# A recommender tower: one more wave of embedding tables looked up by one-hot matmuls in place of gathers, and the gathers' release points

## The chip, the cores and the metric

One core of a Trainium2 chip runs the whole program. The metric is the device time of one execution in microseconds; the kernel before takes 683.83 us, the median of 3 runs (682.86 to 684.26).

## The reference

40 categorical fields, 2048 samples. Each field's id picks a row of 32 floats from the field's table (tables of 1000, 1250, 12500 or 125000 rows). Every pair of fields gives one number through its own 32x32 matrix, and a three-layer perceptron follows:

```
e = stack([tbl_f[ids[:, f]] for f in range(40)], axis=1)        # 2048 x 40 x 32
z[b, p] = sum_de  e[b, i(p), d] * M[p, d, e] * e[b, j(p), e]    # 780 pairs
h = relu(concat([z, dense_ctx]) @ W_top1 + b_top1)              # 796 -> 512
h = relu(h @ W_top2 + b_top2)                                   # 512 -> 256
y = h @ W_top3                                                  # 256 -> 1
```

## The kernel before, in words

**Blocks and steps.** The 2048 samples go through in 8 blocks (0 to 7) of 256, and a block has 25 steps (0 to 24). Embeddings lie transposed, features on partitions and samples on columns, in `xcols`, which has a half for even and one for odd blocks; four fields fill the 128 partitions (quarters of 32). In a step TensorE does, in this order: `multiply` (L736), which writes two slots of pairs into two pairs of PSUM banks `Y` and signals each pair with `s_y`; the items that a plan written at build time puts into the step (`ITEMS`); `add_up` (L755) of the step before, which sums the products that VectorE has made of the step before; and `mlp` (L781), a few matmuls of the perceptron of the block before, two pieces a step in steps 0 to 16 mostly, one piece in steps 17 to 24. Block 0 has no `mlp`. `Y` has three pairs of banks, so TensorE's second pair of a step waits for VectorE's first product of the step before, and `add_up` waits for both.

**VectorE** makes in each step two products of 128x1024 (L1001; L987, or L991 and L993 in steps with diagonal slots), and behind them the one-hot matrices (L970) that the plan has put into this step (`HOT_AT`). It runs them strictly in that order. A product waits for TensorE's pair of banks.

**Two ways to an embedding.** A *cold* wave is four fields gathered by GpSimd: one indirect DMA for each field and half block of 128 samples (L618), into one of 8 row buffers, then turned by TensorE (item "turn", L663) and copied into `xcols` by ScalarE. A *hot* wave is four fields with small tables that lie in SBUF, split into three bf16 parts: VectorE compares the ids, spread over 125 partitions, with a counter and so makes a one-hot matrix for each *place* (8 places for a table of 1000 rows, 10 for 1250), and TensorE multiplies it with the three parts of the tables (item "hot" in two halves, L710): 12 matmuls of 256 columns a place where all four fields take part. Before, waves 0, 1 and 2 (12 fields, 26 places) are hot in every block; block 0 gathers the other 28 in 10 partial waves, blocks 1 to 7 gather them in 7 full waves (56 gathers, 7 turns a block). The hot items of block n stand in block n-1.

**One-hot instructions.** Fields of one wave whose tables have the same number of places share an instruction (`spans`): one of 125x1024 a place in waves 0 and 1, two of 125x512 in wave 2, whose last two places need one only. 16 one-hot places lie in a ring.

**What sets the order.** `items()` places turns and hot halves by their due steps; `hot_steps()` places the one-hots. It counts TensorE's and VectorE's work in each step (units of 10 ns) and adds a place as early as this keeps VectorE no further behind than `LATE`; where it counts VectorE as behind, it waits until the step before the place is used:

```
behind = max(behind, 0) + PRODUCTS - tensor_work(s)
...
    if behind + work > LATE and used[v] > s + 1 or v >= hot_count(1) and s < SPREAD_BY:
        break
```

In block 0, without `mlp`, a step counts 238 for VectorE's products and 208 for TensorE beside its items, so `behind` grows there and is only worked off in later blocks, whatever TensorE really waits. `gather_steps()` gives each gather a moment in thirds of a step; GpSimd waits at a third for `s_y` or for VectorE's `s_prod`.

**Loads.** SyncE issues, in an order of its own with waits for `s_y`: tables of waves 0 and 2, matrices (`mats`), the spread ids of the next blocks (one broadcast a hot wave, L535), the dense features and the perceptron's weights (L564 to L569, steps 10 to 23 of block 0; the first `mlp` waits for all of them). ScalarE and VectorE split the tables into parts in turns (`cast` L849, `rest` L956).

Of the kernel before, what the change touches and what calls it, by code (L numbers as in the profile page):

```python
# [48 lines left out]
TAB = sum(PER.values()) * D  # L49
WAVE_TAB = [(TAB_AT[wave[0]], TAB_AT[wave[-1]] + PER[wave[-1]] * D) for wave in HOT]  # L50


ORDER = [5, 4, 7, 6, 3, 2, 8, 9, 0, 1]
COLD_FIRST = [[f for f in range(GF * g, GF * g + GF) if f not in HOT_FIELDS] for g in ORDER]
# [115 lines left out]
SPREAD_BY = SPREAD_AT + 3  # L170
DENSE_AT, W1_AT, W2_AT = 8, range(10, 24, 2), 23
W_DMAS = ZT + 4
# [23 lines left out]

LANDED, PER_STEP = 10, 2.4

GATHER_EVERY, LANDS_IN = 0.43, 2.5
FREE_WAVES = 3  # L200
# [4 lines left out]
def items():  # L205
# [77 lines left out]
def hot_slot(n, i, t):  # L283

    return hot_count(n) + sum(PLACES[k] for k in hot(n) if k < i) + t

# [90 lines left out]

def runs(fields):

    out = []  # L380
    for f in sorted(fields, key=lambda f: f % GF):
        g, q = divmod(f, GF)
        if out and out[-1][0] == g and out[-1][2] == D * q and out[-1][1] in (0, 2 * D):
            out[-1] = (g, out[-1][1], D * (q + 1))
        else:
            out.append((g, D * q, D * (q + 1)))
    return out


def tower(nc, ids, dense, tables, m_wide, w1, b1, w2, b2, w3, out):  # L390
    ctx = ExitStack()
    with ctx:
# [5 lines left out]

        with nc.sbuf_tensor("tab", [HP, TAB], F32) as tab:
# [109 lines left out]

        casts = [(0, 0), (1, 0), (0, 1), (1, 1), (0, 2), (1, 2), (2, 0), (2, 1), (2, 2)]  # L510
        rests = [(0, 0), (1, 0), (0, 1), (1, 1), (2, 0), (2, 1)]

        def load_tables(engine, i):
            for f in HOT[i]:
                src = tables[f].rearrange("(p t) d -> p (t d)", p=HP)
                for p0, p1 in TAB_ROWS:
                    engine.dma_start(tab[p0:p1, TAB_AT[f]:TAB_AT[f] + PER[f] * D], src[p0:p1, :]).then_inc(s_tab[i], DMA)

        @block.sync
        def _(sp):  # L520
# [27 lines left out]
            for w in range(NS):  # L548
# [31 lines left out]
        def _(pool):  # L580
# [18 lines left out]
            def gather(n, j):  # L599
# [5 lines left out]
                for i, f in enumerate(cold(n)[j]):  # L605
                    q = f % GF
# [24 lines left out]
        def _(pe):  # L631
# [24 lines left out]
            def turn(n, j):  # L656
# [3 lines left out]
                pe.wait_ge(s_rows[slot], landed(n, j))  # L660
                full = {f % GF for f in cold(n)[j]} == set(range(GF))
                for t in range(BT if full else 0):
                    last = pe.transpose(stage(at)[:, t * P:(t + 1) * P], rows[:, slot, t, :], ident[:, :])  # L663
                for t in range(0 if full else BT):
                    for f in cold(n)[j]:
                        q = f % GF
                        last = pe.matmul(stage(at)[D * q:D * (q + 1), t * P:(t + 1) * P], rows[:, slot, t, D * q:D * (q + 1)],  # L667
                                         ident[:, :], start=True, stop=True, skip_group_check=True)
# [144 lines left out]
            pe.wait_ge(s_idh, 1)  # L813
            for i in range(len(HOT)):
# [5 lines left out]
            pe.wait_ge(s_spread, len(HOT))  # L820
            for n in range(NB):
# [20 lines left out]
        def _(act):  # L842
            def cast(i, part):
# [73 lines left out]
            for n in range(NB):  # L917
                for w in range(NS):
# [169 lines left out]
```

## Time and profile before

| | |
|---|---|
| median of 3 runs | 683.83 us (682.86 to 684.26) |
| the profiled execution | 683.17 us, span from first to last instruction 681.4 us |
| mean granted TensorE clock | 0.997 of full speed |
| busy share of the span | PE 97%, PEld 59%, DVE 85%, ACT 26%, POOL 64% |
| gathers | 448 indirect DMAs, 965 ns each on POOL |

PE is TensorE's matmuls, PEld its weight loads, DVE VectorE, ACT ScalarE, POOL GpSimd, SP SyncE. Busy shares are means over the span. A matmul of 32-bit floats shows as two instructions. The chain of waits is followed back from the last instruction; for each piece it has a start, a length and what ran. Block 1 begins near 109 us, block 2 near 190 us, and the next ones every 80 us; the last 23 us are the tail.

### The profile page before, as it was taken

The numbers are of one execution on the slowest core, as the hardware profiler recorded it, in microseconds if no ns is written. First come the engines' busy times: TensorE is split into PE (matmuls) and PEld (weight loads), VectorE is DVE, ScalarE is ACT, GpSimd is POOL, SyncE is SP. The second block draws the span as 40 slices with busy tenths as digits, with TensorE's granted clock in tenths as the row PEclk, the third lists the DMA queues.
The fourth block names the chain that finished last, engine by engine and source line by source line (L and its number), as shares of the span: only waits on it lengthen the run. The fifth ranks groups of instructions, "written<-read, shape, count | busy, mean of one in ns | idle before, by whom it ended". The sixth has DMA issues, their size and how long they took to land.

```text
span 681.4 us, 25912 instructions
## 1 busy us (share of the span) xinstructions
PE 658.0 (97%) x11708; PEld 403.0 (59%) x11708; DVE 576.2 (85%) x751; ACT 180.0 (26%) x438; POOL 433.9 (64%) x462
## 2 busy tenths in 40 slices
PE   6589999999999999999999999999999999999998
PEld 5355555556655566556665566555665566555556
DVE  6779997889999999878997899988998788788870
ACT  6621223211332133212241223221242023402012
POOL 7777777777777776777667766677667776620000
PEclk9999999999999999999999999999999999999999
DMA  5233325001020110200020000210001100100000
GB/s 141 59 101 76 109 65 156 15 15 16 16 63 15 15 17 13 64 15 14 14 61 16 15 14 14 61 16 15 13 14 16 15 15 14 15 7 2 2 2 1
DMA packets 27016, 22.62 MB, mean 33 GB/s; under 512 B 11113, under 2 KB 23193, under 8 KB 26905
## 3 DMA queue, kind: packets, MB, share of 16 engines
q0 software_dynamic: 14336, 7.37, 7.4%
q1 hardware_dynamic: 11954, 13.08, 6.5%
q8 instruction: 93, 1.52, 0.9%
q10 hardware_dynamic: 616, 0.51, 0.3%
q14 instruction: 17, 0.14, 0.1%
HBM read 20.87 MB, written 0.05 MB: 31 GB/s over the span
## 4 chain that ended last, share of the span: by engine, by line
PE 86%; DVE 6%; POOL 4%; issue 2%; DMA 2%; ACT 0%; DVEq 0%; ACTq 0%; POOLq 0%
PE Y L736 29%; PE ZH L755 27%; PE ZH L781 16%; PE ZH L710 8%; POOL rows L618 4%; DVE prod L1001 3%; PE ZH L663 3%; DVE one L970 2%; PE Y L790 1%; DMA rows<-tbl,idx 1%; PE Y L799 1%; PE ZH L790 0%; DVE prod L993 0%; DMA idx<-ids 0%; PE ZH L667 0%
## 5 line engine op out<-in xcount | busy, mean ns | idle before, releaser
L618 POOL DMA_INDIRECT rows<-tbl,idx x448 | 432.5, 965 | 166.6 <-issue 98.2
L1001 DVE TENSOR_TENSOR prod<-Y,xcols 128x1024 f32<-128x1024 f32 x336 | 395.3, 1219 | 67.6 <-PE Y L736 65.4
L736 PE MATMUL Y<-xcols,mats 32*128 32x256 f32 (+1 forms) x3712 | 234.5, 397 | 3.2 <-ACT xcols L859 3.1
L755 PE MATMUL ZH<-prod,sel 128*32 128x256 f32 x3200 | 221.0, 385 | 0.8 <-DVE prod L993 0.6
L736 PEld LDWEIGHTS Y<-xcols,mats 32*128 32x128 f32 (+1 forms) x3712 | 151.2, 170 | 87.2 <-issue 78.1
L859 ACT ACTIVATE xcols<-ZH 32x256 f32<-32x256 f32 (+3 forms) x219 | 82.5, 377 | 264.5 <-PE ZH L710 138.8
L755 PEld LDWEIGHTS ZH<-prod,sel 128*32 128x32 f32 x3200 | 90.1, 109 | 77.6 <-issue 29.1
L781 PE MATMUL ZH<-z,w_sb 128*32 128x256 f32 x1568 | 105.1, 379 | 0.0
L970 DVE TENSOR_SCALAR one<-idb,count 125x512 bf16<-125x512 f16 (+1 forms) x272 | 101.8, 429 | 2.9 <-ACT idb L869 2.7
L882 ACT ACTIVATE z<-ZH 128x256 f32<-128x256 f32 x56 | 21.5, 384 | 212.4 <-PE ZH L781 188.3
L710 PE MATMUL ZH<-one,parts 125*32 125x256 bf16 x2208 | 73.3, 274 | 2.6 <-DVE one L970 2.4
L781 PEld LDWEIGHTS ZH<-z,w_sb 128*32 128x32 f32 x1568 | 51.1, 110 | 33.5
L710 PEld LDWEIGHTS ZH<-one,parts 125*32 125x32 bf16 x2208 | 55.2, 96 | 23.6 <-DVE one L970 12.4
L781 PE MATMUL ZH<-h,w_sb 128*32 128x256 f32 (+1 forms) x476 | 43.8, 379 | 0.0
L991 DVE TENSOR_TENSOR prod<-Y,xcols 128x512 f32<-128x512 f32 x48 | 32.9, 686 | 6.2 <-PE Y L736 5.4
L993 DVE TENSOR_TENSOR prod<-Y,xcols 128x512 f32<-128x512 f32 x48 | 32.7, 681 | 0.0
L781 PEld LDWEIGHTS ZH<-h,w_sb 128*32 128x32 f32 (+1 forms) x476 | 17.8, 108 | 11.8
L663 PE MATMUL ZH<-ident,rows 128*128 128x128 f32 x102 | 22.3, 300 | 1.1 <-DMA rows<-tbl,idx 1.1
L987 DVE TENSOR_TENSOR prod<-Y,xcols 128x1024 f32<-128x1024 f32 x16 | 18.8, 1219 | 3.6 <-PE Y L736 3.6
L663 PEld LDWEIGHTS ZH<-ident,rows 128*128 128x128 f32 x102 | 10.2, 141 | 18.5 <-issue 18.5
L875 ACT ACTIVATE xcols<-xcols 64x256 f32<-64x256 f32 x40 | 16.6, 414 | 0.8
L876 ACT ACTIVATE xcols<-xcols 64x256 f32<-64x256 f32 x40 | 16.5, 413 | 0.5
(48 smaller groups left out, 135.8 us busy)
## 6 DMA issues: line engine op xcount, KB each, us to landing
rows<-tbl,idx POOLq DMA_INDIRECT x448, 2.4
idb<-ids_turned SPq DMA_DIRECT2D x21, 256.0 KB
mats<-m_wide SPq DMA_DIRECT2D x16, 192.0 KB, 2.4
w_sb<-w SPq DMA_DIRECT2D x7, 256.0 KB
tab<-tbl SPq DMA_DIRECT2D x6, 112.0 KB
w_sb<-w SPq DMA_DIRECT2D x1, 512.0 KB
tab<-tbl ACTq DMA_DIRECT2D x4, 112.0 KB
mats<-m_wide SPq DMA_DIRECT2D x5, 64.0 KB
```

The lines of the kernel that those rows point to most:

```text
L618: pool.indirect_dma_start(out=rows[:, slot, t, D * q:D * (q + 1)], out_offset=None, in_=tables[f], in_offset=bass.IndirectOffsetOnAxis(ap= ...
L663: last = pe.transpose(stage(at)[:, t * P:(t + 1) * P], rows[:, slot, t, :], ident[:, :])
L710: last = pe.matmul(stage(at)[D * q:D * (q + 1), :], parts[:, part, c:c + D], one[:, v % HOT_RING, q, :], start=t == 0 and part == 0, stop= ...
L736: last = pe.matmul(Y[p0:p1, bank, cols], mats[D * r:D * (r + 1), u * P + p0:u * P + p1], xcols[D * r:D * (r + 1), n % 2, UNITS[u][1], :], ...
L755: last = pe.matmul(Z[D * q:D * (q + 1), :], sel[:, GF * (SPAN - 1 - o):GF * (SPAN - 1 - o) + 32], prod[:, (2 * s + bank_of(k, q) // 2) % P ...
L781: last = pe.matmul(L[c:c + m, :], w[:, c:c + m], x, start=False, stop=k == MLP_STEPS[j] - 1, skip_group_check=True)
L859: last = act.activation(xcols[p0:p1, n % 2, g, :], stage(PASS[what, n, i])[p0:p1, :], ACT.Copy)
L882: act.activation(z[:, n % 2, tile, :], Z, ACT.Copy).then_inc(s_zs, 1)
L970: last = dve.tensor_scalar(one[:, v % HOT_RING, q0:q1, :], idb[0:HP, n % 2, GF * i + q0:GF * i + q1, :], count[per][:, t:t + 1], None, ALU ...
L991: dve.tensor_tensor(prod[:, half, :, 0:BLK], Y[:, pair:pair + 2, 0:BLK], xcols[:, n % 2, G:G + 1, :].to_broadcast([P, 2, BLK]), ALU.mult)
L993: dve.tensor_tensor(prod[:, half, :, BLK:BANK], Y[:, pair:pair + 2, BLK:BANK], xcols[:, n % 2, g:m + 1:m - g, :], ALU.mult).then_inc(s_pro ...
L1001: dve.tensor_tensor(prod[:, half, :, :].rearrange("p b (u c) -> p b u c", c=BLK), Y[:, pair:pair + 2, :].rearrange("p b (u c) -> p b u c", ...
```

## The change

A fourth hot wave (fields 12, 13, 26 and 37, places 10, 8, 10 and 10) is looked up for blocks 1 to 7, in the order of waves 0, 1, 3, 2. Its one-hot instructions are three for each of the first eight places (one for field 12, one for 13, one for 26 and 37 together) and two for each of the last two. Block 0 gathers as before. Blocks 1 to 7 gather six full waves (48 gathers). Two fields change quarter (`MOVED`). The tables of wave 3 are loaded on SyncE's queue in step 4 of block 0, into the space that the perceptron's first weights take later, and are split in steps 6 to 8; the weights wait for that and come one step later. Ids are spread for four waves. GpSimd waits for `s_y` alone, at halves of a step. Three constants of the plan change.

```diff
-HOT = [(20, 21, 18, 23), (16, 25, 30, 15), (36, 33, 38, 11)]
+HOT = [(20, 21, 18, 23), (16, 25, 30, 15), (36, 33, 38, 11), (12, 13, 26, 37)]
+FIRST_HOT = 3
-PER = {f: 10 if f in (38, 11) else 8 for f in HOT_FIELDS}
+PER = {f: 10 if f in (38, 11, 12, 26, 37) else 8 for f in HOT_FIELDS}
...
-COLD = [[28, 17, 22, 19], [24, 29, 26, 31], [12, 13, 14, 27], [8, 9, 10, 35],
-        [32, 37, 34, 39], [0, 1, 2, 3], [4, 5, 6, 7]]
+COLD = [[28, 17, 22, 19], [24, 29, 14, 31], [8, 9, 10, 27], [32, 39, 34, 35], [0, 1, 2, 3], [4, 5, 6, 7]]
+MOVED = {37: 3, 39: 1}
...
-    return (0, 1, 2) if n in ALL_HOT else (0, 1)
+    return tuple(range(FIRST_HOT)) if n == 0 else (0, 1, 3, 2)
...
-DENSE_AT, W1_AT, W2_AT = 8, range(10, 24, 2), 23
+LATE_TAB_AT, LATE_CASTS = 4, (6, 7, 8)
+DENSE_AT, W1_AT, W2_AT = 9, range(11, 25, 2), 24
...
-LANDED, PER_STEP = 10, 2.4
-GATHER_EVERY, LANDS_IN = 0.43, 2.5
+LANDED, PER_STEP = 10, 2.05
+GATHER_EVERY, LANDS_IN = 0.53, 2.5
...
-            return w >= 8 + 4 * which[1] if n == 0 else w >= 15 + 3 * which[1]
+            rank = hot(which[0]).index(which[1])
+            return w >= 8 + 4 * rank if n == 0 else w >= 12 + 3 * rank
...
+                if w == LATE_TAB_AT:
+                    load_tables(sp, FIRST_HOT)
                 if w in W1_AT:
                     t = W1_AT.index(w)
+                    if t == 0:
+                        sp.wait_ge(s_cast, len(casts))
...
                         if start >= 0:
-                            step, third = divmod(int(3 * start), 3)
-                            if third == 0:
-                                pool.wait_ge(s_y, 2 * step + 1)
-                            else:
-                                pool.wait_ge(s_prod, 2 * step + third)
+                            pool.wait_ge(s_y, int(2 * start) + 1)
...
+                    if n == 0 and w in LATE_CASTS:
+                        cast(*casts[9 + LATE_CASTS.index(w)])
...
+                    if n == 0 and w in LATE_CASTS[:2]:
+                        rest(*rests[6 + LATE_CASTS.index(w)])
```

## Rows read from the trace of the kernel before

**Rows 1.** Busy time by stretch: length, engines (instructions), granted clock, DMA share, GB/s.
```profile
79.00:109.00 30.00, 28.65 (x482) 15.94 (x469) 29.20 (x42) 6.58 (x17) 22.68 (x25) 1.00 0.41 101
200.00:300.00 100.00, 99.81 (x1798) 59.92 (x1790) 92.45 (x117) 24.51 (x63) 74.09 (x78) 1.00 0.12 23
600.00:640.00 40.00, 40.00 (x660) 22.75 (x652) 32.85 (x30) 5.52 (x14) 1.32 (x2) 1.00 0.01 3
```

**Rows 2.** Waits: engine, line, what it waited for, us in total, times, longest.
```profile
DVE prod L1001 <- PE Y L736: 65.4, 121, 3.4
PEld ZH L710 <- DVE one L970: 12.4, 38, 0.7
PE Y L736 <- ACT xcols L859: 3.1, 3, 2.0
```

**Rows 3.** SyncE's queue: its longest wait.
```profile
SPq L525 <- PE ZH L755: 474.0, 7, 79.7
```

**Rows 4.** The chain of waits from 200 to 285 us: start, us, what.
```profile
219.24 1.09 PE Y L736 x16
...
222.20 1.09 PE Y L736 x16
...
225.15 1.09 PE Y L736 x16
...
227.67 1.09 PE Y L736 x16
228.76 0.37 PE ZH L663 x2
...
255.38 1.09 PE Y L736 x16
256.47 1.75 PE ZH L710 x60
...
259.52 1.09 PE Y L736 x16
...
263.66 1.09 PE Y L736 x16
```

**Rows 5.** Steps of TensorE while no gather runs: timeline of PE, 607 to 614 us.
```profile
607.36 1.16 PE L736 MATMUL Y<-xcols,mats 32*128 32x256 f32 x16
...
610.31 1.16 PE L736 MATMUL Y<-xcols,mats 32*128 32x256 f32 x16
```

**Rows 6.** Timeline, one step of block 1: TensorE's multiply and VectorE's answer.
```profile
222.13 1.16 PE L736 MATMUL Y<-xcols,mats 32*128 32x256 f32 x16
...
223.31 2.36 DVE L1001 TENSOR_TENSOR prod<-Y,xcols 128x1024 f32<-128x1024 f32 x2 [0.20 <-PE Y L736]
```

**Rows 7.** Timeline of VectorE in block 0: start, us, instructions, wait.
```profile
26.55 1.36 DVE L956 TENSOR_TENSOR tab<-tab,parts 125x1152 f32<-125x1152 f32 x1 [0.52 <-ACT parts L849]
27.83 0.61 DVE L970 TENSOR_SCALAR one<-idb,count 125x512 bf16<-125x512 f16 x2
...
59.95 1.67 DVE L970 TENSOR_SCALAR one<-idb,count 125x1024 bf16<-125x1024 f16 x4
61.53 2.35 DVE L1001 TENSOR_TENSOR prod<-Y,xcols 128x1024 f32<-128x1024 f32 x2
...
79.34 2.35 DVE L987 TENSOR_TENSOR prod<-Y,xcols 128x1024 f32<-128x1024 f32 x2
81.60 3.04 DVE L970 TENSOR_SCALAR one<-idb,count 125x512 bf16<-125x512 f16 x10
84.56 2.34 DVE L1001 TENSOR_TENSOR prod<-Y,xcols 128x1024 f32<-128x1024 f32 x2
86.82 2.55 DVE L970 TENSOR_SCALAR one<-idb,count 125x512 bf16<-125x512 f16 x8
89.30 2.34 DVE L1001 TENSOR_TENSOR prod<-Y,xcols 128x1024 f32<-128x1024 f32 x2
```

**Rows 8.** Groups by line: gathers, xcount, busy us, mean ns, idle before.
```profile
L618 POOL DMA_INDIRECT rows<-tbl,idx x448 | 432.5, 965 | 166.6 <-issue 98.2 <-DVE prod L1001 39.4 <-PE Y L736 19.8
```

**Rows 9.** The chain of waits at the border of blocks 0 and 1.
```profile
107.05 5.76 DMA rows<-tbl,idx
```

More of the change, by code:

```diff
@@ L49, with quarter @@
 TAB = sum(PER.values()) * D
+FIRST_TAB = sum(PER[f] for f in FIRST_FIELDS) * D
 WAVE_TAB = [(TAB_AT[wave[0]], TAB_AT[wave[-1]] + PER[wave[-1]] * D) for wave in HOT]
 ORDER = [5, 4, 7, 6, 3, 2, 8, 9, 0, 1]
-COLD_FIRST = [[f for f in range(GF * g, GF * g + GF) if f not in HOT_FIELDS] for g in ORDER]
-COLD = [[28, 17, 22, 19], [24, 29, 26, 31], [12, 13, 14, 27], [8, 9, 10, 35],
-        [32, 37, 34, 39], [0, 1, 2, 3], [4, 5, 6, 7]]
-ALL_HOT = tuple(range(NB))
+COLD_FIRST = [[f for f in range(GF * g, GF * g + GF) if f not in FIRST_FIELDS] for g in ORDER]
+COLD = [[28, 17, 22, 19], [24, 29, 14, 31], [8, 9, 10, 27], [32, 39, 34, 35], [0, 1, 2, 3], [4, 5, 6, 7]]
+MOVED = {37: 3, 39: 1}
+def quarter(f, n):
+    return MOVED.get(f, f % GF) if n > 0 else f % GF
 def hot(n):
-    return (0, 1, 2) if n in ALL_HOT else (0, 1)
+    return tuple(range(FIRST_HOT)) if n == 0 else (0, 1, 3, 2)
 def cold(n):
-    return COLD_FIRST if n == 0 else COLD if n in ALL_HOT else COLD[:3] + [list(HOT[2])] + COLD[3:]
+    return COLD_FIRST if n == 0 else COLD
 def plan():
@@ L283, in hot_slot @@
 def hot_slot(n, i, t):
-    return hot_count(n) + sum(PLACES[k] for k in hot(n) if k < i) + t
+    return hot_count(n) + sum(PLACES[k] for k in hot(n)[:hot(n).index(i)]) + t
 def hot_count(n):
@@ L375, in gather_steps, with runs @@
     return at
-def runs(fields):
+def runs(fields, n):
     out = []
-    for f in sorted(fields, key=lambda f: f % GF):
+    for f in sorted(fields, key=lambda f: quarter(f, n)):
         g, q = divmod(f, GF)
-        if out and out[-1][0] == g and out[-1][2] == D * q and out[-1][1] in (0, 2 * D):
-            out[-1] = (g, out[-1][1], D * (q + 1))
+        r = quarter(f, n)
+        if q == r and out and out[-1][0] == g and out[-1][3] == D * q and out[-1][1] == out[-1][2] and out[-1][1] in (0, 2 * D):
+            out[-1] = (g, out[-1][1], out[-1][2], D * (q + 1), D * (r + 1))
         else:
-            out.append((g, D * q, D * (q + 1)))
+            out.append((g, D * q, D * r, D * (q + 1), D * (r + 1)))
     return out
@@ L397, in sem @@
             return ctx.enter_context(nc.semaphore(name))
-        with nc.sbuf_tensor("tab", [HP, TAB], F32) as tab:
+        with nc.sbuf_tensor("tab", [HP, FIRST_TAB], F32) as tab:
             pass
@@ L404, in tower @@
         mats = sb("mats", [P, NU * P], F32)
+        with nc.sbuf_tensor("late_tab", [HP, TAB - FIRST_TAB], F32) as late_tab:
+            pass
         w1_sb = sb("w1_sb", [P, ZT, HID1], F32)
@@ L507, in landed, with table @@
             return sum(BT * len(cold(a)[b]) * DMA for a, b in waves[k % RING:k + 1:RING])
-        casts = [(0, 0), (1, 0), (0, 1), (1, 1), (0, 2), (1, 2), (2, 0), (2, 1), (2, 2)]
-        rests = [(0, 0), (1, 0), (0, 1), (1, 1), (2, 0), (2, 1)]
+        casts = [(0, 0), (1, 0), (0, 1), (1, 1), (0, 2), (1, 2), (2, 0), (2, 1), (2, 2), (3, 0), (3, 1), (3, 2)]
+        rests = [(0, 0), (1, 0), (0, 1), (1, 1), (2, 0), (2, 1), (3, 0), (3, 1)]
+        def table(i):
+            c0, c1 = WAVE_TAB[i]
+            return tab[:, c0:c1] if i < FIRST_HOT else late_tab[:, c0 - FIRST_TAB:c1 - FIRST_TAB]
         def load_tables(engine, i):
@@ L516, in load_tables @@
                 for p0, p1 in TAB_ROWS:
-                    engine.dma_start(tab[p0:p1, TAB_AT[f]:TAB_AT[f] + PER[f] * D], src[p0:p1, :]).then_inc(s_tab[i], DMA)
+                    c = TAB_AT[f] - WAVE_TAB[i][0]
+                    engine.dma_start(table(i)[p0:p1, c:c + PER[f] * D], src[p0:p1, :]).then_inc(s_tab[i], DMA)
         @block.sync
@@ L660, in turn @@
                 pe.wait_ge(s_rows[slot], landed(n, j))
-                full = {f % GF for f in cold(n)[j]} == set(range(GF))
+                full = {quarter(f, n) for f in cold(n)[j]} == set(range(GF))
                 for t in range(BT if full else 0):
@@ L813, in _ @@
             pe.wait_ge(s_idh, 1)
-            for i in range(len(HOT)):
+            for i in range(FIRST_HOT):
                 widen(i)
@@ L819, in _ @@
                 fill(*what)
-            pe.wait_ge(s_spread, len(HOT))
+            pe.wait_ge(s_spread, FIRST_HOT)
             for n in range(NB):
@@ L848, in cast @@
                 c0, c1 = WAVE_TAB[i]
-                act.activation(parts[:, part, c0:c1], tab[:, c0:c1], ACT.Copy).then_inc(s_cast, 1)
+                act.activation(parts[:, part, c0:c1], table(i), ACT.Copy).then_inc(s_cast, 1)
             def save_cols(what, n, i):
@@ L857, in save_cols @@
                     act.wait_ge(s_prod, 2 * (n - 1) * NS)
-                for g, p0, p1 in runs(HOT[i] if what == "hot" else cold(n)[i]):
-                    last = act.activation(xcols[p0:p1, n % 2, g, :], stage(PASS[what, n, i])[p0:p1, :], ACT.Copy)
+                for g, p0, r0, p1, r1 in runs(HOT[i] if what == "hot" else cold(n)[i], n):
+                    last = act.activation(xcols[p0:p1, n % 2, g, :], stage(PASS[what, n, i])[r0:r1, :], ACT.Copy)
                 last.then_inc(s_free, 1)
@@ L902, in _ @@
             load_tables(act, 1)
-            for i in range(len(HOT)):
+            for i in range(FIRST_HOT):
                 spread(i)
@@ L943, in ids_fp16 @@
             def ids_fp16():
-                for j, f in enumerate(HOT_FIELDS):
+                for j, f in enumerate(FIRST_FIELDS):
                     last = dve.tensor_copy(idh[:, :, j:j + 1], idx[:, 0:BT, f:f + 1])
@@ L955, in rest @@
                 dve.wait_ge(s_cast, casts.index((i, part)) + 1)
-                dve.tensor_tensor(tab[:, c0:c1], tab[:, c0:c1], parts[:, part, c0:c1], ALU.subtract).then_inc(s_rest, 1)
+                dve.tensor_tensor(table(i), table(i), parts[:, part, c0:c1], ALU.subtract).then_inc(s_rest, 1)
             def one_hot(v):
```

16 lines of the change are left out of this document (9 added, 7 removed).

## The prediction

> **What bounds the kernel now.** I read busy time by stretch first [rows 1]: from 200 to 300 us TensorE (PE) is busy for 99.81 of 100 us at full clock, VectorE (DVE) for 92.45 and GpSimd (POOL) for 74.09; without gathers, from 600 to 640 us, PE is busy for all of 40.00. In the second half of block 0, 79 to 109 us, the order turns: VectorE has 29.20 of 30.00, PE 28.65. The waits agree [rows 2]: VectorE waits for TensorE's banks for 65.4 us in all, TensorE's multiply for ScalarE 3.1, its lookups for one-hots 12.4. So blocks 1 to 7 are bound by TensorE, with some 8 us of VectorE free in each 100, and block 0 from step 15 on by VectorE. GpSimd is not a bound: 56 gathers of 0.965 us and about 0.3 us between two make 70.8 us of an 80 us block [rows 8]. A step with two pieces of the perceptron lasts 222.20 - 219.24 = 2.96 us, with one 227.67 - 225.15 = 2.52 [rows 4], and 2.95 where no gather runs (610.31 - 607.36) [rows 5]: gathers cost TensorE's steps nothing.
>
> **What the change costs TensorE.** A half of five places makes a short step 4.14 us long (259.52 - 255.38), so 1.62 more; the next half, in which two places have only two of four fields, gives the same (263.66 - 259.52) [rows 4]. Wave 3 is two such halves: 3.24 us. A turn of a full wave is 0.37 us [rows 4], and seven disappear. Six of the seven lookups stand in blocks 1 to 6, one in block 0. For blocks 1 to 7: 6 x 3.24 - 7 x 0.37 = +16.8 us. This is on the path, since TensorE has no idle time there to hide it.
>
> **What it costs VectorE.** A place of wave 3 takes three instructions for t < 8 (two of 125x256, one of 125x512) and two after that (one of each): 28 instructions, 18 narrow and 10 of 512. From start to start [rows 7] ten of 512 take 84.56 - 81.60 = 2.96 us, 0.296 each; eight take 2.48 (89.30 - 86.82), four of 1024 take 1.58 (61.53 - 59.95), 0.395 each. No row has 125x256. Above it is bounded by 0.296, below by half of that, 0.148; the step from 1024 to 512 saves 0.10, so half of that again gives 0.246, which I take (it lies by the 512 row). A wave is then 18 x 0.246 + 10 x 0.296 = 7.39 us (5.6 to 8.3). The Trainium skill, page "VectorE: DVE Perf Modes", section on the TRN2 errata, says that each instruction from SBUF pays a fixed cost whatever its size, and finds about 150 cycles of it at 0.96 GHz; by its four elements a cycle a 256-wide one would be (150 + 64) / 0.96 = 223 ns, an estimate, and the sum below 2.9 us lower. By the same formula 512 gives 290 ns, where the row has 296. It speaks against cutting a wave into narrow instructions, as here.
>
> *Block 0.* From step 15 on VectorE sets the pace, so its work comes straight onto the time: 7.39. The table splitting adds two subtractions of 1216 columns in steps 6 and 7; one of 1152 takes 27.83 - 26.55 = 1.28 us from start to start [rows 7], so 2 x 1.35 = 2.7. Below, both could hide where block 0 waits for gathers (0), above they are paid in full. I take the sum, +10.1 us.
>
> *Blocks 1 to 6.* Here the one-hots come in bursts. The plan of `hot_steps()` counts VectorE behind by 728 (7.3 us) at the end of block 0 before, by 1158 after; before, that is gone at the end of block 1 (12), after, the new work lets it shrink only to 816, 488, 394, 254, 173. While it counts so, a place is made only in the step before its use. Worked out from the code, steps 19 to 22 of blocks 1 and 2 hold 15, 13, 10 and 8 one-hot instructions, and the hot halves stand in steps 20 to 23. VectorE is then continuously at work from the first product of step 19, which begins 1.18 us behind TensorE's multiply (223.31 - 222.13) [rows 6]: four pairs of products at 81.60 - 79.34 = 2.26 us [rows 7], 7.39 for wave 3, 2.96 + 2.48 for wave 2; after the last one-hot TensorE has one place (1.62 / 5 = 0.32) and the rest of a short step (2.52 - 1.09 = 1.43). Together 1.18 + 9.04 + 7.39 + 5.44 + 1.75 = 24.8 us for steps 19 to 23. TensorE alone needs 5 x 2.52 + 4 x 1.62 + 0.37 = 19.45. Excess 5.35 a block. In block 3 one place of wave 3 is made earlier: 24.0 against 19.45, 4.6. In blocks 4 to 6 the burst is cut in two: steps 17 to 19 take 1.18 + 2 x 2.26 + 5.03 (two and five places) + 1.75 = 12.5 against 3 x 2.52 + 3.24 + 0.37 = 11.2, steps 20 to 22 take 1.18 + 4.52 + 5.44 + 1.75 = 12.9 against 10.8 to 11.2; 3.3 together. Sum 2 x 5.35 + 4.6 + 3 x 3.3 = 25.2, less 0.8 that block 1 pays before for such a burst of wave 2 (12.9 against 12.1): +24.4 us. Bursts of waves 0 and 1 fit (two pairs of products and 3.16 us of one-hots, about 11.0 us for three steps in which TensorE needs 11).
>
> **What costs nothing.** Eight table loads and one more broadcast a block on SyncE's queue are hidden by its own waiting (474.0 us before the dense loads, which stand behind the broadcasts) [rows 3]; the matrices queued behind the table loads are issued five steps ahead. The weights, a step later, still have about two steps until the first `mlp`; if that cover goes, it is one late transfer, at most what the late gather at the border of blocks 0 and 1 took, 5.76 us [rows 9]. ScalarE's extra split lies in block 0, where it is idle most of the time. The gathers' waits: GpSimd now waits for TensorE's banks, which come before VectorE's products, so no gather is released later in its step; the eight gathers fewer a block free GpSimd, on which nothing waits in blocks 1 to 7. What is saved is bounded by that one late gather, -5.8 us, and the longest loss is as much; I take 0.
>
> **Sum.** 10.1 + 16.8 + 24.4 = +51.3 us on the profiled execution's 683.17 (its span of 681.4 and 1.8 around it): 734.5, taken as 734. The profiled execution lies 0.7 below the median of the runs, which is less than the terms are sure to.
>
> **Rivals.**
> *TensorE's work alone counts.* If the ring of 16 places and the three pairs of banks even out the bursts, only 16.8 and block 0's 10.1 remain: 710 us. For it: over a block VectorE's work (about 71 us + 7.4) still fits into TensorE's 83. Against it: the plan doesn't use the free steps 0 to 10, and at 81.60 [rows 7] products already stand behind a burst. 13%.
> *Rows come late.* With unevenly long steps a gather released by a count of banks may land late, or collide with more broadcasts, as at 107.05, where one took 5.76 us [rows 9]. A wait of 2 to 4 us in each of seven blocks on top: 748 to 762 us. Against it: GpSimd has more room than before. 7%.
> *Faster.* If gathers held the steps, taking away 8 of 56 would pay: the turns (-2.6) and the late gather (-5.8), with the lookups in time that TensorE loses now: 675 us. It decides from the point at which a step without gathers is shorter than one with them; 2.95 against 2.96 [rows 4, 5] says it isn't. 3%.
> *The change does nothing to the path* (the lookups fill TensorE's waits exactly): 683 us. TensorE has 0.2 us of 100 idle. 1%.
>
> **How the numbers follow.** The forecast, bursts included, has 76%. Its own range goes from 722 (narrow instructions at 0.148, so 1.8 less in each of seven waves) to 741, with the 5.8 us of one late transfer to 747. The range of 8 in 10 reaches a little towards the first rival and stops short of the worst of late rows: 714 to 748. Faster by over 0.2% (about what a measurement of this kernel can tell from no change) 3%, within 0.2% 1%, slower 96%.
>
> **What would show it.** Right: 278 places of one-hots in the trace, with blocks 1 and 2 about 8 us longer than before and 6 a little over 6; VectorE busy without a gap over steps 19 to 22 of blocks 1 and 2; TensorE's lookups waiting for one-hots there, far over 12.4 us; POOL with 392 gathers; the narrow one-hot near 0.25 us from start to start. Wrong: block lengths that grow by 2.9 only (the first rival), waits of the turns for rows (the second), steps without items shorter than 2.95 us (the third).

## The result: 731.27 us, 6.9% slower

The changed kernel takes 731.27 us (median of 8 runs, 729.95 to 733.53), the kernel before 684.04 beside it (8 runs, 682.86 to 686.09). The ratio is 1.0687 [1.0667, 1.0708]. The profiled execution took 732.33 with a span of 730.5, so the span grew by 49.1 us. The forecast was 734.

Lines have moved in the changed kernel: L736 is L753 (multiply), L755 is L772 (sums), L710 is L727 (lookups), L663 is L680 (turns), L970 is L989 (one-hots), L1001 is L1020 (products), L956 is L975 (second table parts), L618 is L635 (gathers). Where the tables' load was moved (runs 5 and 9), they are one less.

Busy time by stretch of the changed kernel, columns as in [rows 1]; the first runs from 79 us, as there, to the end of block 0, which comes 13 us later than before:

```profile
79.00:122.00 43.00, 38.98 (x722) 21.84 (x720) 41.30 (x78) 10.96 (x29) 28.66 (x31) 1.00 0.33 84
200.00:300.00 100.00, 97.26 (x1808) 56.74 (x1804) 85.47 (x137) 27.63 (x72) 55.23 (x55) 1.00 0.11 23
```

TensorE loses only 2.74 us of 100 by this view, against 0.19 before, and VectorE's share even fell (85.47 after 92.45). By shares alone the kernel still looks bound by TensorE. The waits show more (engine, line, what it waited for, us in total, times, longest):

```profile
POOL rows L635 <- PE Y L753: 186.4, 157, 4.7
DVE prod L1020 <- PE Y L753: 70.7, 120, 6.6
PEld ZH L727 <- DVE one L989: 37.4, 112, 0.9
PE ZH L727 <- DVE one L989: 7.6, 20, 1.8
```

The weight loads of the lookups wait 37.4 us for one-hots, 12.4 before [rows 2], in 112 waits of at most 0.9. They mostly pass for busy time: the same 60 matmuls take 3.04 us instead of 1.75 (below). GpSimd waits for TensorE's banks, as the change wants it, and VectorE for TensorE still 70.7 (65.4 before): elsewhere in the block than where it is late.

VectorE in steps 19 to 23 of block 2 (timeline: start, us, instructions, wait):

```profile
269.13 2.36 DVE L1020 TENSOR_TENSOR prod<-Y,xcols 128x1024 f32<-128x1024 f32 x2 [0.17 <-PE Y L753]
271.40 3.43 DVE L989 TENSOR_SCALAR one<-idb,count 125x256 bf16<-125x256 f16 x15
274.75 2.34 DVE L1020 TENSOR_TENSOR prod<-Y,xcols 128x1024 f32<-128x1024 f32 x2
277.02 2.96 DVE L989 TENSOR_SCALAR one<-idb,count 125x256 bf16<-125x256 f16 x13
279.89 2.35 DVE L1020 TENSOR_TENSOR prod<-Y,xcols 128x1024 f32<-128x1024 f32 x2
282.16 2.71 DVE L989 TENSOR_SCALAR one<-idb,count 125x512 bf16<-125x512 f16 x10
284.78 2.35 DVE L1020 TENSOR_TENSOR prod<-Y,xcols 128x1024 f32<-128x1024 f32 x2
287.05 2.19 DVE L989 TENSOR_SCALAR one<-idb,count 125x512 bf16<-125x512 f16 x8
289.14 1.22 DVE L1020 TENSOR_TENSOR prod<-Y,xcols 128x1024 f32<-128x1024 f32 x1
```

The 15, 13, 10 and 8 one-hots stand where they were forecast, and from 269.13 on VectorE waits for nothing. (The first two rows of one-hots name one shape of two: 15 are 10 narrow ones and 5 of 512, 13 are 8 and 5.) TensorE's side:

```profile
267.95 1.16 PE L753 MATMUL Y<-xcols,mats 32*128 32x256 f32 x16
...
272.36 3.04 PE L727 MATMUL ZH<-one,parts 125*32 125x256 bf16 x60 [0.36 <-DVE one L989]
...
282.91 2.52 PE L727 MATMUL ZH<-one,parts 125*32 125x256 bf16 x60
...
291.15 1.15 PE L753 MATMUL Y<-xcols,mats 32*64 32x256 f32 x32
```

Five places took 1.75 us before [rows 4]; here 3.04 and 2.52, because each waits for its one-hot. The five steps take 291.15 - 267.95 = 23.2 us. And the chain of waits there (start, us, what), which before held nothing but TensorE in such steps:

```profile
268.02 1.09 PE Y L753 x16
269.13 2.36 DVE prod L1020 x2
271.49 0.80 DVE one L989 x4
272.32 2.51 DVE one L989 x11
274.83 2.26 DVE prod L1020 x2
277.10 0.24 DVE one L989 x2
277.41 1.66 DVE one L989 x7
279.11 1.32 PE ZH L727 x27
```

Block lengths, from the first product of a block to that of the next (the last to the end of the span), in us, with those of the experiments below. Each row is one profiled execution, "time" is the median of the run; the executions of runs 1 and 3 were 4 us longer than their medians:

| | 0 | 1 | 2 | 3 | 4 | 5 | 6 | 7 | time |
|---|---|---|---|---|---|---|---|---|---|
| before | 85.1 | 81.5 | 80.0 | 79.9 | 80.2 | 79.9 | 80.2 | 91.1 | 684.04 |
| after | 98.0 | 86.6 | 87.3 | 86.7 | 86.4 | 85.8 | 84.7 | 91.5 | 731.27 |
| 1 plan | 99.5 | 90.9 | 83.8 | 83.5 | 83.8 | 84.7 | 83.7 | 91.5 | 722.52 |
| 2 few one-hots | 94.6 | 82.9 | 83.6 | 83.5 | 85.1 | 85.2 | 84.6 | 91.5 | 715.10 |
| 3 one part | 101.4 | 86.6 | 87.3 | 86.6 | 86.1 | 87.3 | 84.5 | 91.5 | 732.90 |
| 4 more gathers | 99.1 | 87.0 | 87.7 | 86.6 | 86.5 | 85.9 | 84.7 | 91.5 | 732.97 |
| 5 tables early | 95.3 | 86.6 | 87.4 | 86.6 | 86.4 | 85.8 | 84.7 | 91.5 | 729.59 |
| 6 no second parts | 91.8 | 86.6 | 87.3 | 86.5 | 86.4 | 85.8 | 84.6 | 91.5 | 727.14 |
| 7 plan, before | 86.4 | 79.8 | 80.0 | 79.8 | 80.2 | 79.8 | 80.2 | 91.1 | 682.76 |
| 8 wave 2 in odd blocks | 87.1 | 77.0 | 84.4 | 77.2 | 84.3 | 79.4 | 84.9 | 90.7 | 689.83 |
| 9 three edits | 93.9 | 83.3 | 83.4 | 83.6 | 83.0 | 83.7 | 82.9 | 91.5 | 711.12 |
| 10 wave's order | 95.9 | 85.7 | 84.4 | 83.5 | 83.0 | 83.7 | 82.9 | 91.5 | 715.49 |
| 11 release, before | 85.5 | 80.8 | 80.0 | 79.8 | 80.2 | 79.8 | 80.2 | 91.1 | 683.78 |
| 12 wave 2 not in block 7 | 85.3 | 81.1 | 80.0 | 79.8 | 80.2 | 79.8 | 77.0 | 91.5 | 680.23 |

### The profile page after: what moved, and what is told of

It reads as the page before. It is cut to its first block, busy times and chain, and to the rows that moved or that the text cites. A ratio compares the mean times of both kernels' runs of the same rounds, so it can differ in the third digit from the quotient of the medians.

```text
span 730.5 us, 27636 instructions
## 1 busy us (share of the span) xinstructions
PE 693.9 (95%) x12492; PEld 419.1 (57%) x12492; DVE 617.8 (85%) x953; ACT 183.8 (25%) x441; POOL 391.1 (54%) x406
## 4 chain that ended last, share of the span: by engine, by line
PE 76%; DVE 13%; POOL 4%; issue 3%; ACT 2%; DMA 1%; ACTq 0%; DVEq 0%
PE Y L753 25%; PE ZH L772 23%; PE ZH L798 14%; PE ZH L727 10%; DVE prod L1020 6%; DVE one L989 6%; POOL rows L635 4%; PE ZH L680 2%; ACT xcols L876 2%; PE Y L807 1%; DMA rows<-tbl,idx 1%; PE Y L816 1%; PE ZH L807 0%; DVE late_tab L975 0%; DVE prod L1006 0%
## 5 line engine op out<-in xcount | busy, mean ns | idle before, releaser
L635 POOL DMA_INDIRECT rows<-tbl,idx x392 | 389.6, 994 | 275.2 <-PE Y L753 186.4
L1020 DVE TENSOR_TENSOR prod<-Y,xcols 128x1024 f32<-128x1024 f32 x336 | 395.3, 1219 | 71.0 <-PE Y L753 70.7
L753 PE MATMUL Y<-xcols,mats 32*128 32x256 f32 (+1 forms) x3712 | 235.0, 397 | 4.2 <-ACT xcols L876 4.1
L772 PE MATMUL ZH<-prod,sel 128*32 128x256 f32 x3200 | 223.1, 386 | 3.1 <-ACT h L906 2.2
L753 PEld LDWEIGHTS Y<-xcols,mats 32*128 32x128 f32 (+1 forms) x3712 | 151.6, 170 | 89.0 <-issue 77.7
L989 DVE TENSOR_SCALAR one<-idb,count 125x512 bf16<-125x512 f16 (+2 forms) x468 | 143.0, 375 | 2.9 <-ACT idb L886 2.8
L772 PEld LDWEIGHTS ZH<-prod,sel 128*32 128x32 f32 x3200 | 92.8, 110 | 76.2 <-issue 30.9
L727 PE MATMUL ZH<-one,parts 125*32 125x256 bf16 x3006 | 111.1, 275 | 11.4 <-DVE one L989 7.6
L727 PEld LDWEIGHTS ZH<-one,parts 125*32 125x32 bf16 x3006 | 69.0, 96 | 58.0 <-DVE one L989 37.4
L798 PEld LDWEIGHTS ZH<-h,w_sb 128*32 128x32 f32 (+1 forms) x476 | 18.6, 108 | 11.4
L680 PE MATMUL ZH<-ident,rows 128*128 128x128 f32 x88 | 19.3, 301 | 0.0
L680 PEld LDWEIGHTS ZH<-ident,rows 128*128 128x128 f32 x88 | 8.8, 141 | 15.2 <-issue 15.2
```

Source lines behind the costliest of these rows:

```text
L635: pool.indirect_dma_start(out=rows[:, slot, t, D * q:D * (q + 1)], out_offset=None, in_=tables[f], in_offset=bass.IndirectOffsetOnAxis(ap= ...
L727: last = pe.matmul(stage(at)[D * q:D * (q + 1), :], parts[:, part, c:c + D], one[:, v % HOT_RING, q, :], start=t == 0 and part == 0, stop= ...
L753: last = pe.matmul(Y[p0:p1, bank, cols], mats[D * r:D * (r + 1), u * P + p0:u * P + p1], xcols[D * r:D * (r + 1), n % 2, UNITS[u][1], :], ...
L772: last = pe.matmul(Z[D * q:D * (q + 1), :], sel[:, GF * (SPAN - 1 - o):GF * (SPAN - 1 - o) + 32], prod[:, (2 * s + bank_of(k, q) // 2) % P ...
L798: last = pe.matmul(L[c:c + m, :], w[:, c:c + m], x, start=False, stop=k == MLP_STEPS[j] - 1, skip_group_check=True)
L989: last = dve.tensor_scalar(one[:, v % HOT_RING, q0:q1, :], idb[0:HP, n % 2, GF * i + q0:GF * i + q1, :], count[per][:, t:t + 1], None, ALU ...
```

## The experiments

The theory is that of the forecast: three costs, VectorE's and the table work in block 0, TensorE's work for the lookups, and VectorE's bursts, which come late because the plan of `hot_steps()` counts it behind. The rivals are that only TensorE's work counts, that gathers or their release hold the steps, and that rows come late.

**1. The plan's counter is capped** (the changed kernel).

```diff
-        behind = max(behind, 0) + PRODUCTS - tensor_work(s)
+        behind = max(min(behind, 110), 0) + PRODUCTS - tensor_work(s)
```

> The changed kernel with one line of the plan changed: VectorE's counted lag is held to 110 (1.1 us), about what TensorE's three pairs of banks allow in truth, so that one-hots of blocks 2 to 7 are spread over nearly all steps instead of standing in the step before their use. Theory (the excess over TensorE's work is bursts of one-hots): blocks 1 to 6 fall to about 83.5 us each, 2.9 to 3.5 above before, and the time to 714 us (708 to 719). Rival (TensorE's own added work makes all of it, bursts are evened out by the buffers anyway): no change, 731 +- 2.

722.52 us, 1.0565 [1.0542, 1.0588]. Blocks 2 to 6 fall from 84.7 to 87.3 down to 83.5 to 84.7: same instructions, spread out, and VectorE waits for TensorE between them. Two steps of block 2 there:

```profile
264.73 2.36 DVE L1020 TENSOR_TENSOR prod<-Y,xcols 128x1024 f32<-128x1024 f32 x2 [0.32 <-PE Y L753]
267.00 0.74 DVE L989 TENSOR_SCALAR one<-idb,count 125x256 bf16<-125x256 f16 x3
268.54 2.35 DVE L1020 TENSOR_TENSOR prod<-Y,xcols 128x1024 f32<-128x1024 f32 x2 [0.80 <-PE Y L753]
```

The expected 714 was missed in block 1, which rose to 90.9. A one-hot of block 2 that now stands at the head of block 1 waits for its ids, and everything queued behind it on VectorE with it:

```profile
131.67 0.49 DVE L989 TENSOR_SCALAR one<-idb,count 125x1024 bf16<-125x1024 f16 x1 [6.10 <-DMA idb<-ids_turned]
```

**2. Only the first instruction of each place of wave 3** (the changed kernel).

```diff
-                for q0, q1, per in spans(i):
+                for q0, q1, per in spans(i)[:1] if i == 3 else spans(i):
```

> The changed kernel, plan unchanged, but of wave 3 VectorE makes only the one-hots of its first field (one narrow instruction a place in place of two or three); TensorE does all its lookups with whatever stands in the other quarters. Theory (bursts on VectorE): the chain through steps 19 to 23 falls below TensorE's own work, blocks 1 to 6 come to some 83 us, block 0 loses some 4 us; 708 us (703 to 714). Rival (TensorE's added lookups make the time): only block 0 gains, 727 us.

715.10 us, 1.0453 [1.0433, 1.0474]. Blocks 1 to 3 fall to 82.9 to 83.6, blocks 4 to 6 hardly. So the burst of blocks 1 to 3 is wave 3's, and what blocks 4 to 6 still have over before (84.6 to 85.2 against 79.9 to 80.2) has in it wave 2's burst of 10 and 8, which this run leaves. For that reason the expected 708 was missed. It also times the narrow instruction: five take 1.05 us from start to start, 0.21 each.

```profile
264.29 1.13 DVE L989 TENSOR_SCALAR one<-idb,count 125x256 bf16<-125x256 f16 x5
265.34 2.34 DVE L1020 TENSOR_TENSOR prod<-Y,xcols 128x1024 f32<-128x1024 f32 x2
```

**3. Only one of three parts in wave 3's lookups**, so a third of TensorE's matmuls there (the changed kernel).

```diff
-                    for part in range(3):
+                    for part in range(1 if i == 3 else 3):
...
```

> The changed kernel, but TensorE looks wave 3 up with only the first of the three parts of the tables: 4 matmuls a place in place of 12, so 2.2 us less of TensorE's work a wave, VectorE's one-hots unchanged. Theory (in the bursts TensorE waits for one-hots): little is gained, 725 to 731 us. Rival (TensorE's work is what counts in blocks 1 to 6): 6 x 2.2 = 13 us less, 718 us.

732.90 us, 1.0707 [1.0662, 1.0753]: nothing gained, against the rival's 718 and also against the 725 that was the better end of my own. TensorE of this run in the same half of block 2 waits at every place:

```profile
275.81 0.29 PE L727 MATMUL ZH<-one,parts 125*32 125x256 bf16 x4 [0.36 <-DVE one L989]
276.37 0.29 PE L727 MATMUL ZH<-one,parts 125*32 125x256 bf16 x4 [0.27 <-DVE one L989]
277.03 0.29 PE L727 MATMUL ZH<-one,parts 125*32 125x256 bf16 x4 [0.36 <-DVE one L989]
```

In the burst VectorE sets the time, whatever TensorE's share is: steps 19 to 22 of block 2 take 5.62, 5.14, 4.89 and 4.36 us in this run and in the changed kernel. What this execution has more than the changed kernel is mostly at a low clock: steps 17 and 18 of block 0 take 4.30 and 3.02 us instead of 2.62 and 2.27, with a granted clock of 0.50 from 97 to 103 us, and step 19 of block 5 takes 4.47 instead of 3.05.

**4. Eight more gathers a block**, of two columns each, in place of those removed (the changed kernel).

```diff
+                for t in range(BT if n > 0 and j < GF else 0):
+                    f = HOT[3][j]
+                    pool.indirect_dma_start(
+                        out=extra[:, (n - 1) * GF * BT + j * BT + t, :], out_offset=None, in_=tables[f].rearrange("v (a b) -> (v a) b", b=2),
+                        in_offset=bass.IndirectOffsetOnAxis(ap=idx[:, n * BT + t, f:f + 1], axis=0),
+                    ).then_inc(s_extra, DMA)
...
```

> The changed kernel with the 8 gathers a block that it saves put back as idle ones: after each of the first four waves of blocks 1 to 7 two more indirect DMAs of 128 rows (8 bytes each, into a spare tile that nobody reads). Theory (GpSimd is no bound, gathers cost the steps nothing): 731 +- 2. Rival (gathers hold the steps, and their removal was a gain hidden in the result): slower by 4 us or more.

732.97 us, 1.0719 [1.0695, 1.0743], which overlaps the changed kernel's interval. The gathers that went were worth nothing on the path: putting them back costs nothing that the intervals show. The rows that they brought were smaller, so only their issue is tested.

**5. The fourth wave's tables loaded at the head** (the changed kernel).

```diff
+                    load_tables(sp, 3)
...
-                if w == LATE_TAB_AT:
-                    load_tables(sp, FIRST_HOT)
```

> The changed kernel with wave 3's tables loaded at the head (behind wave 2's) instead of in step 4 of block 0. Theory (block 0's step 5 waits 3.2 us for rows because their gather lands beside the table loads, and the wait lets TensorE's clock fall): block 0 loses 3 to 5 of its 12.9 extra us, 727 us (724 to 729). Rival (the table splitting on VectorE makes steps 5 to 9 long): no change, 731.

729.59 us, 1.0657 [1.0614, 1.0701]; the expected 727 was missed, and the interval doesn't part it from the changed kernel. Block 0 is shorter, 95.3 after 98.0: step 5 takes 5.8 us, as before the change, instead of 8.9. What it was in the changed kernel (its chain of waits):

```profile
43.62 6.21 DMA rows<-tbl,idx
49.82 0.14 issue
49.96 0.86 PE ZH L684 x9
...
51.03 1.71 PE ZH L772 x15
```

A gather took 6.21 us to land beside the table loads. The stretches of the changed kernel, and below them those of this run:

```profile
44.00:48.00 4.00, 2.74 (x64) 2.07 (x64) 3.29 (x5) 1.54 (x5) 3.08 (x4) 1.00 1.00 269
48.00:50.00 2.00, 0.04 (x3) 0.07 (x6) 0.00 (x0) 0.31 (x1) 1.39 (x3) 0.88 0.48 130
50.00:53.00 3.00, 3.00 (x32) 1.78 (x36) 0.00 (x0) 1.60 (x2) 2.39 (x3) 0.51 0.14 24
```

```profile
44.00:48.00 4.00, 3.04 (x68) 2.23 (x64) 3.79 (x7) 1.28 (x4) 3.08 (x4) 1.00 0.91 262
50.00:53.00 3.00, 3.00 (x47) 1.97 (x46) 1.72 (x2) 0.98 (x1) 2.39 (x3) 1.00 0.09 16
```

With the loads there the DMA engines are busy for all of 4 us, TensorE stands still for about 3, and then runs at a granted clock of 0.51, that is at 1.2 GHz: 15 matmuls of the sums take 1.71 us there, 16 of them 0.86 at 285.43 with the clock at 1.00 (both from the chain). The kernel before had a DMA share of 0.72 in the same four microseconds, and clock 1.00 afterwards. How late the gather comes differs from one execution to the next: with the loads in step 4, step 5 takes 8.3 to 10.4 us in runs 1 to 4, but 6.6 in run 6 and 5.9 in run 10 (there step 6 is 0.5 longer), and neither of these two moves the loads. Without loads there it takes 5.8 to 6.0 in every run. So these 3.1 us are what one execution lost, not a fixed price.

**6. No second parts of wave 3's tables** (the changed kernel).

```diff
-        rests = [(0, 0), (1, 0), (0, 1), (1, 1), (2, 0), (2, 1), (3, 0), (3, 1)]
+        rests = [(0, 0), (1, 0), (0, 1), (1, 1), (2, 0), (2, 1)]
...
```

> The changed kernel without the two subtractions that split wave 3's tables on VectorE in steps 6 and 7 of block 0 (the second and third part become copies of the first). As predicted (they come straight onto VectorE's time there): 2.7 us less, 728.5. Rival (block 0's wait for rows hides them): no change, 731.

727.14 us, 1.0633 [1.0591, 1.0675]. Block 0 is 6.2 us shorter: steps 6 and 7 give back 1.3 each, as reckoned, steps 8 and 9 together 1.05, and step 5 2.3. Step 5 need not be the edit's doing, as it differs by as much between executions (run 5). Steps 8 and 9 together take over 7.1 us in every run with the second parts and under 6.7 in every run without. In the changed kernel TensorE waits there for one-hots that stand behind the second subtraction, and its granted clock is 0.50, the level of 1.2 GHz, afterwards:

```profile
61.79 1.71 PE L727 MATMUL ZH<-one,parts 125*32 125x256 bf16 x48 [1.82 <-DVE one L989]
```

```profile
64.00:66.00 2.00, 2.00 (x20) 1.01 (x16) 2.00 (x4) 0.38 (x1) 1.70 (x2) 0.50 0.09 16
```

**7. The cap alone, on the kernel before**: run 1's line, and a guard that no one-hot of block 2 is made before step 6 of block 1.

```diff
-            if behind + work > LATE and used[v] > s + 1 or v >= hot_count(1) and s < SPREAD_BY:
+            if behind + work > LATE and used[v] > s + 1 or v >= hot_count(1) and s < SPREAD_BY or v >= hot_count(2) and s < NS + 6:
```

> The kernel before with VectorE's counted lag held to 110 and no one-hot of block 2 before step 6 of block 1. Theory (bursts cost only where the plan counts a false lag, and before that is block 1 alone): block 1 loses 0.8 to 1.3 us, 682.7 us; the other blocks stay at 80. Rival: no change within 0.5.

682.76 us, 0.9979 [0.9960, 0.9997]. Block 1 is 1.7 us shorter: 0.9 in steps 20 to 22, where its burst stood, and 0.8 in step 1, which waits for the late gather of [rows 9]. That step differs between executions: 4.5 us before, 3.7 here and in run 11, 5.0 in run 12. Block 0 is 1.3 us longer here, but 0.2 in run 12, which has the same two lines, so the edit doesn't explain it.

**8. The other way: wave 2 looked up in blocks 1, 3, 5, 7 only** (the kernel before, with 7's edits and the gathers' spacing made shorter).

```diff
-ALL_HOT = tuple(range(NB))
+ALL_HOT = (0, 1, 3, 5, 7)
-LANDED, PER_STEP = 10, 2.4
+LANDED, PER_STEP = 10, 2.6
-GATHER_EVERY, LANDS_IN = 0.43, 2.5
+GATHER_EVERY, LANDS_IN = 0.4, 2.5
```

> The other way round: the kernel before with wave 2 not looked up but gathered in blocks 2, 4 and 6 (64 gathers there), with the lag held as in g_before_plan and the gathers paced at 0.4 of a step. Theory (TensorE's work sets blocks 1 to 7, a wave's lookup costs 3.24 us, its turn 0.37): 3 x 2.87 = 8.6 us less, and 1 for the plan, 674 us (671 to 678). Rival (GpSimd becomes the bound, 64 gathers of 1.25 us being 80 us, and rows come late): 683 us or more.

689.83 us, 1.0085 [1.0060, 1.0110]: missed by 16. Blocks 1, 3 and 5 fall to 77.0, 77.2 and 79.4, but blocks 2, 4 and 6 rise to over 84. Its stretches of blocks 2 and 3:

```profile
186.00:270.00 84.00, 81.02 (x1476) 49.01 (x1471) 71.65 (x92) 21.47 (x56) 63.57 (x68) 0.98 0.12 25
270.00:347.00 77.00, 76.66 (x1372) 45.54 (x1368) 67.08 (x77) 21.52 (x56) 58.51 (x61) 1.00 0.12 26
```

and its waits:

```profile
POOL rows L618 <- issue: 118.0, 387, 0.3
PE ZH L663 <- DMA rows<-tbl,idx: 11.8, 9, 2.6
```

Now TensorE waits 11.8 us for rows, and GpSimd waits for nothing but its own issue (no gap over 0.3 us): at about 1.25 us a gather, 64 of them are 80 us, no less than a block. The kernel stands between two bounds, and one wave more a block is too much on either side.

**9. Three edits on the changed kernel**: cap and guard (1, 7), tables early (5), the wave's order (10).

> The changed kernel with everything that the runs so far found put right: lag held to 110, no one-hot of block 2 before step 6 of block 1 (a_plan waited 6.1 us there for the spread ids), tables loaded at the head, and wave 3 in the order 13, 12, 26, 37, so that one 125x768 instruction serves three fields (18 one-hot instructions a wave in place of 28). Theory (what is left is TensorE's added work and block 0): blocks 1 to 6 at 82.9, block 0 some 8 above before, 708 us (704 to 713), still slower than before. Rival (the wave is only badly scheduled): within 1% of before, under 691 us.

711.12 us, 1.0402 [1.0379, 1.0425]. Little is left of the bursts (some of it in block 1, where steps 20 to 22 take 13.8 us): blocks 1 to 6 last 82.9 to 83.7. What is left over before is 8.8 us in block 0, 18.2 in blocks 1 to 6 and 0.4 in block 7.

**10. The wave's order alone**: fields 13 and 12 change places, so that the fields with equally many places stand together and a place takes one instruction of 768 and, for t < 8, one of 256; 18 instructions instead of 28.

```diff
-HOT = [(20, 21, 18, 23), (16, 25, 30, 15), (36, 33, 38, 11), (12, 13, 26, 37)]
+HOT = [(20, 21, 18, 23), (16, 25, 30, 15), (36, 33, 38, 11), (13, 12, 26, 37)]
-MOVED = {37: 3, 39: 1}
+MOVED = {12: 1, 13: 0, 37: 3, 39: 1}
```

> The changed kernel with only the order of wave 3 changed to 13, 12, 26, 37: 18 one-hot instructions a wave in place of 28, some 1.6 us less of VectorE's work, the plan otherwise as it was. Theory (VectorE's bursts): 1.6 us less in block 0 and more than that in blocks 2 to 6, since the plan's counted lag is worked off sooner, 712 us (708 to 718). Rival (TensorE's work alone): only block 0's 1.6, 730 us.

715.49 us, 1.0466 [1.0449, 1.0484]: 16 us for the same columns in fewer instructions. The instructions alone are worth 1.25 us a wave, as steps 15 and 16 of block 0 show (9.54 us instead of 10.79). Most of the gain comes from the plan: with less work per place `hot_steps()` counts 968 at the end of block 0 instead of 1158 and nothing at the end of block 3, so the bursts go there as well.

**11. The gathers released by TensorE's banks, nothing else** (the kernel before).

```diff
-                            step, third = divmod(int(3 * start), 3)
-                            if third == 0:
-                                pool.wait_ge(s_y, 2 * step + 1)
-                            else:
-                                pool.wait_ge(s_prod, 2 * step + third)
+                            pool.wait_ge(s_y, int(2 * start) + 1)
```

> The kernel before with one part of the change alone: gathers released by TensorE's pairs of banks at halves of a step instead of thirds with VectorE's products. As predicted (nothing waits for GpSimd in blocks 1 to 7): no change, 683.8 +- 1. Rival (earlier releases help block 0's border, where a gather is late by some 3 us): 681 to 682.

683.78 us, 1.0005 [0.9996, 1.0014]: nothing.

**12. Wave 2 gathered instead of looked up in block 7 alone** (the kernel before, with 7's edits).

```diff
-ALL_HOT = tuple(range(NB))
+ALL_HOT = tuple(range(NB - 1))
```

> A candidate to beat both kernels: g_before_plan, and wave 2 gathered instead of looked up in block 7 alone, where GpSimd has nothing left to do after 601 us. Theory (a lookup costs TensorE 3.24, a turn 0.37, and GpSimd has room there): block 6 loses 3.2 us, block 7 gains 0.4; 680 us (678.5 to 681.5). Rival (rows come late as in m246): 683 us or more.

680.23 us, 0.9956 [0.9942, 0.9969]: 0.4% faster than the kernel before. Block 6, which makes block 7's lookups, gives back 3.2 us, and the gathers that take their place fit, as GpSimd has little else to do towards the end (17.47 of the last 92 us):

```profile
510.00:587.00 77.00, 76.72 (x1372) 45.69 (x1374) 60.91 (x61) 20.41 (x53) 53.26 (x57) 1.00 0.10 15
587.00:679.00 92.00, 88.08 (x1236) 53.81 (x1236) 59.05 (x56) 15.92 (x39) 17.47 (x19) 0.99 0.04 6
```

## Why the prediction was right, step by step

**TensorE's work (+16.8) held, a little on the low side.** With the bursts nearly gone, run 9's blocks 1 to 6 are 18.2 us longer than before, and 20.1 longer than run 7's, whose block 1 lacks a burst and part of a wait that the kernel before has there. Run 2's blocks 2 and 3 lie 3.6 over before where 2.87 was reckoned. Much of these 0.5 to 0.7 a block stands at the blocks' borders: step 0 of blocks 2 and 3 takes 3.9 and 4.1 us in the changed kernel and in run 9, and 3.4 and 3.3 before (in block 3 without the turn of 0.37 that it has now). At these borders the chain of waits of the kernel before holds only TensorE and VectorE; in the changed kernel it runs through ScalarE, which the forecast has in no term outside block 0:

```profile
294.70 0.41 ACT xcols L893
295.14 0.38 ACT z L899
295.55 0.48 ACT h L906
...
296.43 0.64 PE ZH L772 x8
```

The plan has a turn of the next block in step 24 there, where before the last one stands in step 23. No run moves it back, so that this is the cause isn't shown. The first rival's 710 is what run 9 takes, 711: it needed another plan and fewer instructions, not just the ring and the banks.

**The bursts (+24.4) had the right mechanism and place, and a size too large.** Blocks 1 to 7 grew by 36.2 in all, so 36.2 - 16.8 = 19.4; measured directly, the changed kernel's blocks 1 to 6 against run 9's, it is 17.6. Run 1 removes 11.4 us in blocks 2 to 6 by moving the one-hots alone, run 2 removes the burst of blocks 1 to 3 by their number; run 3 shows that TensorE's matmuls have no part in it. The size: steps 19 to 23 of block 2 took 23.2 instead of 24.8. Wave 3's one-hots took (274.75 - 271.40) + (279.89 - 277.02) = 6.22 us, not 7.39, and wave 2's (284.78 - 282.16) + (289.14 - 287.05) = 4.71, not 5.44 as in block 0 [rows 7]. The step that was off is the price of an instruction, of both widths. One of 512 takes 0.262 us there instead of 0.296, and with that the 13 of the second row leave 0.20 for a narrow one instead of 0.246. The 0.296 was a mean over unlike ones: of the 18 of 512 in [rows 7] fourteen take about 0.26 us from start to start and four 0.41 to 0.47, each of the four at the end of a gather on GpSimd.

By the Trainium skill, page "VectorE: DVE Perf Modes", section on the TRN2 errata, 223 ns was the estimate for the narrow one. The trace is nearer to it than to my halving, but lower, and lower for 512 too (262 against 290 ns; the 296 that seemed to agree was the mean). That an instruction has a fixed cost is borne out: run 10's 18 instructions take less time than 28 for the same columns.

The reading that the burst of blocks 4 to 6 is cut in two, with wave 2's own behind wave 3's, was right too (run 2); there a block grew by 5.5 on average with the lookups, against 6.2 reckoned. Of the signs that were named, blocks 1, 2 and 6 grew by 5.1, 7.3 and 4.5 us instead of about 8, 8 and 6. Block 1 grew less than block 2 because the kernel before already pays there for a burst (0.9, run 7) and in step 1 for a late gather (4.5 us, 3.3 after the change).

**Block 0 (+10.1) was too small: 12.9.** Its steps, in us, each from its first product to that of the next step:

| steps | 0 to 4 | 5 | 6, 7 | 8, 9 | 10 to 14 | 15 to 24 |
|---|---|---|---|---|---|---|
| before | 22.25 | 5.77 | 6.11 | 6.47 | 15.18 | 29.33 |
| after | 21.47 | 8.95 | 8.78 | 7.63 | 15.18 | 35.95 |
| 5 tables early | 21.89 | 5.83 | 8.79 | 7.27 | 15.44 | 36.13 |
| 6 no second parts | 21.16 | 6.64 | 6.11 | 6.58 | 15.29 | 35.99 |
| 10 wave's order | 23.36 | 5.90 | 9.32 | 7.43 | 15.22 | 34.71 |

The two second parts cost 1.3 each in steps 6 and 7 (run 6), as reckoned. The wave's one-hots took 91.21 - 87.82 = 3.39 and 96.35 - 93.47 = 2.88 (timeline of VectorE in the changed kernel), together 6.27 instead of 7.39, and steps 15 to 24 grew by 6.6. Two costs were in no term. What failed first is the step that has the eight table loads hidden by SyncE's waiting: I weighed SyncE's queue and what stands behind it there, but not the DMA engines, where the gathers share their time. The loads cost step 5 3.1 us (8.9 against 5.8, run 5), inside the 5.76 that I had named as a price and put on the weights instead; in other executions it is between 0.1 and 4.6. The "rows late" rival thus struck once, and not at the blocks' borders. The second cost stands behind the subtractions: steps 8 and 9 are 1.2 us longer, at the low clock that run 6 takes away. Against both, steps 0 to 4 are 0.8 shorter; in the runs they differ between 21.2 and 23.4.

**What was to cost nothing did**: eight gathers fewer (run 4), their release (run 11). The rival "faster" falls with them. Block 7's 0.4 is a turn: of the seven turns that go, blocks 1 to 6 lose eight, and block 7 has four instead of three.

Two errors partly cancel: the bursts 5.0 too high, block 0 2.8 too low. They come out 2.2 too high in a span of 730.5. That the forecast is so near is thus partly luck.

## What to carry to other kernels

An engine with time to spare on average can set the pace where its work stands together: look at the order in which the instructions are queued, not at its share, and at what writes that order; here a counter of backlog that never forgot. Work on short rows is counted in instructions: two fields exchanged saved 1.25 us a wave, and because the plan reckons with it too, 16 us in all. Before shifting work between two paths (gathers and lookups), reckon both bounds per block, since the better split may be one block's worth only (run 12). A price that is read as a mean over a few instructions may be a mean of two prices: look at them one by one.

## What the hardware showed that I had not expected

After TensorE had stood still for about 3 us in block 0 its granted clock was 0.51 for the next 3, so the late gather is paid twice. A one-hot instruction takes from start to start, as medians of the traces, 0.196 us for 256 columns, 0.262 for 512, 0.329 for 768 (run 9) and 0.395 for 1024: worked out from these, 0.129 for the instruction and 0.067 for each 256 columns. A gather beside one-hots is longer: 2.50 us against 0.94 for the next one (timeline of GpSimd in the changed kernel, block 2). The 125 gathers that overlap one-hots take 1.10 on average, the 267 others 0.94, and the mean of all rose from 965 ns [rows 8] to 994, as the group's row shows:

```profile
283.18 2.50 POOL L635 DMA_INDIRECT rows<-tbl,idx  x1 [2.39 <-PE Y L753]
285.99 0.94 POOL L635 DMA_INDIRECT rows<-tbl,idx  x1 [0.31 <-issue]
```

```profile
L635 POOL DMA_INDIRECT rows<-tbl,idx x392 | 389.6, 994 | 275.2 <-PE Y L753 186.4
```
